# A two-block network on one core: another order of the steps, and no zero products on TensorE

**Profile.** How to read it: one execution, slowest core, us unless ns; L and a number is a source line. 1 busy time by engine, 2 the same in 40 slices (tenths; PEclk the granted TensorE clock), 3 DMA queues, 4 the chain that set the end, 5 groups by cost and what they waited for, 6 DMA issues and landing times.

```text
span 5148.7 us, 54829 instructions
## 1 busy us (share of the span) xinstructions
PE 4193.1 (81%) x18639; PEld 2082.1 (40%) x18669; DVE 4050.5 (79%) x5964; ACT 2378.0 (46%) x4341; POOL 1569.2 (30%) x1036
## 2 busy tenths in 40 slices
PE   3455788888888888888888888888888888887777
PEld 2122434444343444444343444434354444434343
DVE  5486878889788988978787888978798898877522
ACT  1333454544545454554545454454545445454322
POOL 0142424323242423324142332324242332414100
PEclk9677899999999999999999999999999999998887
DMA  1475766767676766768566676766666676767400
GB/s 54 122 173 137 160 161 147 157 148 169 159 169 157 159 160 142 173 150 179 145 157 159 151 159 151 169 158 162 151 158 158 145 174 158 169 150 163 89 19 29
DMA packets 241436, 753.44 MB, mean 146 GB/s; under 512 B 37650, under 2 KB 132659, under 8 KB 171524
## 3 DMA queue, kind: packets, MB, share of 16 engines
q1 hardware_dynamic: 241156, 749.95, 63.0%
HBM read 647.30 MB, written 101.71 MB: 145 GB/s over the span
## 4 chain that ended last, share of the span: by engine, by line
DVE 34%; PE 33%; ACT 10%; issue 9%; DMA 6%; POOL 5%; SPq 2%; another core or an unknown queue 0%; DVEq 0%; ACTq 0%; POOLq 0%
DVE state L1450 8%; DVE u L1445 6%; PE m L978 5%; DVE mt L1538 4%; POOL state L599 4%; DMA state<-dtx_scratch 4%; PE m L950 4%; PE m L990 3%; PE pd L1175 2%; PE y L1042 2%; ACT shared L839 2%; DVE front L1272 2%; SPq L454 2%; DVE front L1387 2%; DVE front L1274 1%
## 5 line engine op out<-in xcount | busy, mean ns | idle before, releaser
L599 POOL TENSOR_TENSOR state<-state,bc 128x1024 f32<-128x1024 f32 x512 | 1205.3, 2355 | 2048.0 <-DVE u L1445 2048.0
L1450 DVE TENSOR_TENSOR_SCAN state<-decay,u 128x1024 f32<-128x1024 f32 x512 | 1168.4, 2282 | 31.2 <-ACT decay L769 21.4
L950 PE MATMUL m<-w_gu,hats_m 128*128 128x480 f32 (+1 forms) x1536 | 698.2, 596 | 78.0 <-DVE front L1363 73.2
L769 ACT ACTIVATE decay<-decay,a_neg 128x511 f32<-128x511 f32 x1024 | 683.1, 714 | 54.5 <-DMA decay<-dt_scratch 54.3
L1445 DVE TENSOR_TENSOR u<-state,bc 128x1024 f32<-128x1024 f32 x512 | 649.6, 1269 | 40.6 <-DMA state<-dtx_scratch 36.3
L978 PE MATMUL m<-w_dn,front 128*128 128x256 f32 (+1 forms) x1536 | 431.8, 427 | 71.3 <-ACT front L705 71.3
L950 PEld LDWEIGHTS m<-w_gu,hats_m 128*128 128x128 f32 x1536 | 291.0, 200 | 423.2 <-issue 253.5
L1042 PE MATMUL y<-state,sel 128*32 128x512 f32 x2048 | 292.7, 645 | 203.3 <-POOL state L599 203.1
L978 PEld LDWEIGHTS m<-w_dn,front 128*128 128x128 f32 (+1 forms) x1536 | 300.4, 208 | 193.1 <-ACT front L705 103.1
L686 ACT ACTIVATE front<-m 128x240 f32<-128x240 f32 (+1 forms) x384 | 139.5, 364 | 395.7 <-PE m L950 377.1
L990 PE MATMUL m<-hats_m,w_in 128*128 128x512 f32 x512 | 287.2, 692 | 33.9 <-DVE front L1404 16.5
(11 more groups left out here) (258 smaller groups left out, 7270.0 us busy)
## 6 DMA issues: line engine op xcount, KB each, us to landing
decay<-dt_scratch SPq DMA_DIRECT2D x256, 1024.0 KB, 7.3
state<-dtx_scratch SPq DMA_DIRECT2D x256, 1024.0 KB, 11.4
qk_scratch<-shared SPq DMA_DIRECT2D x64, 384.0 KB, 3.0
shared<-qk_scratch SPq DMA_DIRECT2D x384, 64.0 KB
kh<-qk_scratch SPq DMA_DIRECT2D x384, 64.0 KB
xs_scratch<-front SPq DMA_DIRECT2D x16, 1024.0 KB, 6.1
dt_scratch<-front SPq DMA_DIRECT2D x256, 64.0 KB, 1.9
dtx_scratch<-hats_m SPq DMA_DIRECT2D x256, 64.0 KB, 1.7
```

Of the source, the lines that this page charges most:

```text
L599: eng.tensor_tensor(st, st, bc[:, 1:2, :].to_broadcast([P, WIDE, L]), ALU.mult).then_inc(scan_pool.sem, scan_pool.step(f"c{r}{h}"))
L769: ins = eng.activation(d, d, ACT.Exp, scale=a_neg[:, g:g + 1])
L950: mm = eng.matmul(f.bank(f"gu{t}{p}")[:, 0:2 * width], f.norm.hat_t[:, k, t * P:(t + 1) * P], w_gu[:, k, 2 * lo:2 * (lo + width)], start=( ...
L1450: eng.tensor_tensor_scan(st, decay[:, n % ND, h * WIDE * L:(h + 1) * WIDE * L], u[:, :], 0.0, ALU.mult, ALU.add).then_inc(scan_dve.sem, sc ...
```

**Timings so far.**

| what | before |
|---|---|
| median time of 3 runs | 5151.92 us |
| profiled execution, its own time | 5150.52 us |
| its span in the profile | 5148.7 us |
| VectorE busy | 4050.5 us (79%) |
| TensorE busy (products) | 4193.1 us (81%) |
| ScalarE busy | 2378.0 us (46%) |
| GpSimd busy | 1569.2 us (30%) |
| DMA, share of 16 engines and rate | 63.0%, 146 GB/s |
| mean granted clock of TensorE | 0.908 |
| last product of the last scan (GpSimd) ends | 4832.2 us |

**Reference program.**

```python
x = x + 0.5 * ffn4(LN(x))   # gate, up, down: 256 -> 704 -> 256, every operand quantised to FP4 in blocks of 16
x = x + mamba(LN(x))        # W_in, causal convolution, silu, W_x, softplus dt, scan over 512 rows, W_out
x = x + 0.5 * ffn4(LN(x))   # the same weights as the first
x = x + 0.5 * lora(LN(x))   # base product plus 8 rank-8 experts, softmax router
x = x + attention(LN(x))    # 16 heads of 16, causal, alibi bias
x = x + 0.5 * lora(LN(x))   # the same weights as above

# the scan of mamba: 512 inner channels x 16 states for each batch
h = exp(dt_t[..., None] * A) * h + (dt_t * x_t)[..., None] * B_t[:, None, :]
y = einsum('bds,bs->bd', h, C_t)
```

**Modification.** The order of the parts in a step of the first thread becomes: first FFN of batch n, second FFN of batch n-2, head of batch n. The residual stream has five buffers instead of four. The pace gives way to a table for each engine and thread with one time for each step (PE_PLAN, DVE_PLAN, ACT_PLAN, POOL_PLAN, SP_PLAN), with a period of 273.0609. All zero products and their matrix go. The replicated B and C of the scan are loaded under a semaphore each, in the first round rather than ahead of it; B's load waits only for VectorE's last product of the scan before. The load of `skip` moves to round 1. The scratch for dynamic DMA is set to 1024 bytes. The arithmetic on the data stays.

The core of the diff (the tables, some 200 lines, are cut to a line each):

```diff
-NU, ND, NX = 3, 2, 4
+NU, ND, NX = 3, 2, 5
-        zero16 = sb("zero16", [P, P], BF16)
-        WORK = [(w, n) for step in range(B + LAG) for w, n in (("back", step - LAG), ("front", step), ("head", step)) if 0 <= n < B]
+        WORK = [(w, n) for step in range(B + LAG) for w, n in (("front", step), ("back", step - LAG), ("head", step)) if 0 <= n < B]
-        bc_saved, bc_loaded = sem("bc_saved"), sem("bc_loaded")
+        bc_saved, bc_loaded = sem("bc_saved"), [sem(f"bc_loaded{w}") for w in range(2)]
-        PERIOD = 298.94
-        FRONT_PACE = (2.8, 5.6, 20.9, 31.3, 41.1, 54.7, 55.1, 57.3, 62.6, 82.7, 84.7, 87.1, 94.6, 98.1, 105.9, 112, 117.8, 118.3,
...
-        SCAN_PACE = (273.6, 295.5, 309.3, 323.5, 333.5, 339.5, 340.3, 353, 361.4, 363.4, 383.7, 383.8, 395.6, 414.9, 417.5, 424.8,
...
-                     558.8, 559.3, 567.4, 567.8, 569.2, 575, 612.5, 613.1)
-        BACK_PACE = (705.5, 710.4, 713.1, 730.7, 732, 741.8, 744.9, 747.4, 754.9, 772.7, 783, 804.7, 817, 817.5, 817.9, 824,
...
-                     953.6, 954.3, 955.8, 979.6, 1003.8, 1010.4, 1013.5, 1034.9)
+        PERIOD = 273.0609
+        DVE_PLAN = (
+            {0: -116.1432, 6: -109.4888, 11: -104.0545, 21.2: -91.285, 22.2: -79.42, 23.2: -90.5199, 24.5: -82.5345, 27.8: -77.3845,
...
+            {13: 174.6455, 14.15: 182.0343, 17.5: 158.359, 18.65: 183.9935, 24: 161.3436, 25.15: 176.1458, 28.5: 196.1134, 29.65: 198.3655,
...
+        ACT_PLAN = (
...
+            {9.5: 176.0194, 10.3: 161.702, 11.1: 177.893, 11.9: 168.7783, 20.5: 170.6724, 21.3: 144.2486, 22.1: 154.7176, 22.9: 183.8679,
...
+             163.5: 394.8322, 164.3: 382.5221, 165.1: 392.1596, 165.9: 380.6767, 174.5: 421.8045, 175.3: 417.6006, 176.1: 389.5278,
+             176.9: 410.0667, 198: 440.4636, 203: 445.3371},
+            {5: 727.0719, 9: 735.5667, 12: 697.922, 16: 739.8549, 19: 748.9077, 21: 754.2012, 29: 758.3281, 33: 759.9529, 35: 764.8357,
...
+             143: 990.4071, 147: 996.6051, 150: 1007.9008, 152: 1005.6032})
+        SP_PLAN = (
...
+             85.35: 861.4542, 94.15: 899.9407, 102.95: 912.8563, 154: 1009.3898})
-                for w, at in (("back", 0), ("front", FFN_US), ("head", 2 * FFN_US)):
+                for w, at in (("front", 0), ("back", FFN_US), ("head", 2 * FFN_US)):
-            def paced(thread, length, pace, steps=B):
-                grid = np.linspace(0, length, len(pace))
+            def planned(thread, n, steps=B):
                 for i in range(steps):
+                    at = min(plan[n].values())
                     for t in thread(i):
-                        yield PERIOD * i + np.interp(t, grid, pace)
+                        at = plan[n].get(round(t, 3), at)
+                        yield PERIOD * i + at
-            weave(paced(first, 2 * FFN_US + HEAD_US, FRONT_PACE, B + LAG), paced(second, SCAN_US, SCAN_PACE), paced(third, BACK_US, BACK_PACE))
+            weave(planned(first, 0, B + LAG), planned(second, 1), planned(third, 2))
@@ sync
-                yield 0
-                if i:
-                    eng.wait_ge(scan_pool.sem, scan_pool.after(i - 1, f"c{ROUNDS - 1}{PARTS - 1}"))
-                eng.wait_ge(bc_saved, 16 * (i + 1))
-                for w in range(2):
+                def load_bc(w):
+                    if i and w == 0:
+                        eng.wait_ge(scan_dve.sem, scan_dve.after(i - 1, f"u{ROUNDS - 1}{PARTS - 1}"))
+                    if i and w == 1:
+                        eng.wait_ge(scan_pool.sem, scan_pool.after(i - 1, f"c{ROUNDS - 1}{PARTS - 1}"))
+                    eng.wait_ge(bc_saved, 16 * (i + 1))
...
+                                  ).then_inc(bc_loaded[w], 16)
...
                 for r in range(ROUNDS):
...
                     yield ROUND_AT(r) - 10.9
+                    if r == 0:
+                        load_bc(0)
...
+                    if r == 0:
+                        yield ROUND_AT(r) - 8
+                        load_bc(1)
+                    if r == 1:
+                        yield ROUND_AT(r) - 8
+                        load_skip()
@@ tensor
-            mine = {"y": False, "pd": False}
-
-            def keep(site):
-
-                bank = Y if mine["y"] else PD if mine["pd"] else None
-                for _ in range(KEEP.get(site, 0) if bank is not None else 0):
-                    eng.matmul(bank[:, :].rearrange("p (o l) -> p o l", o=L // P), zero16[:, :],
-                               minus16[:, :].rearrange("p (o l) -> p o l", o=1).to_broadcast([P, L // P, P]),
-                               start=False, stop=False, skip_group_check=True)
...
-                keep(f"{own} x")
...
-                        keep(f"{own} gu{t}{p}")
...
-                    keep(f"sum{r}")
@@ kernel
-    nc = _bacc.Bacc("TRN2", target_bir_lowering=False, num_devices=1)
+    nc = _bacc.Bacc("TRN2", target_bir_lowering=False, num_devices=1, dynamic_dma_scratch_size=1024)
```

More of the change, by code:

```diff
@@ L345, in build @@
         HEAD_US, SCAN_US = 60, ROUND_AT(ROUNDS) + 26
-        KEEP = {"a": 1, "back gu22": 5, "e230": 5, "lora0 x": 10, "s012": 3, "s122": 3, "s131": 3, "s230": 21, "sum1": 2, "sum10": 3,
-                "sum11": 3, "sum12": 2, "sum2": 2, "sum3": 5, "sum6": 2, "sum7": 3, "sum9": 4}
-        PERIOD = 298.94
-        FRONT_PACE = (2.8, 5.6, 20.9, 31.3, 41.1, 54.7, 55.1, 57.3, 62.6, 82.7, 84.7, 87.1, 94.6, 98.1, 105.9, 112, 117.8, 118.3,
-                      139.7, 148.3, 152.4, 170.9, 174.1, 186, 197.2, 207.7, 211.6, 215.4, 221.4, 223, 225.8, 234.2, 239.5, 253.7,
-                      265.5, 270.3, 274.5, 283.4, 293.2, 293.9)
-        SCAN_PACE = (273.6, 295.5, 309.3, 323.5, 333.5, 339.5, 340.3, 353, 361.4, 363.4, 383.7, 383.8, 395.6, 414.9, 417.5, 424.8,
-                     430.4, 432.8, 444.3, 444.3, 451.2, 451.5, 466.3, 476.4, 482.2, 492.2, 504.2, 509.2, 513.7, 514, 541, 547.1,
-                     558.8, 559.3, 567.4, 567.8, 569.2, 575, 612.5, 613.1)
-        BACK_PACE = (705.5, 710.4, 713.1, 730.7, 732, 741.8, 744.9, 747.4, 754.9, 772.7, 783, 804.7, 817, 817.5, 817.9, 824,
-                     835.9, 836.7, 837.5, 849, 856.4, 861, 866.6, 882.2, 888.9, 890.3, 892.8, 917.2, 918.6, 919.7, 921.4, 926.6,
-                     953.6, 954.3, 955.8, 979.6, 1003.8, 1010.4, 1013.5, 1034.9)
+        PERIOD = 273.0609
+        PE_PLAN = (
[30 rows of a table added]
+        DVE_PLAN = (
[25 rows of a table added]
+        ACT_PLAN = (
[30 rows of a table added]
+        POOL_PLAN = (
[7 rows of a table added]
+        SP_PLAN = (
[9 rows of a table added]
         def GROUP_AT(k):
@@ L368, in heads, with run @@
             return att_bank[event][:, 0:n * width].rearrange("p (g l) -> p g l", g=n)
-        def run(eng, ffn, head, scan, lora, attention):
+        def run(plan, ffn, head, scan, lora, attention):
             def first(step):
-                for w, at in (("back", 0), ("front", FFN_US), ("head", 2 * FFN_US)):
+                for w, at in (("front", 0), ("back", FFN_US), ("head", 2 * FFN_US)):
                     n = step - LAG if w == "back" else step
@@ L468, in load_gate, with load_skip @@
                     eng.dma_start(gate[:, n % 2, :], gz_scratch[i, c]).then_inc(gate_loaded[n % 2], 16)
-                yield 0
-                if i:
-                    eng.wait_ge(scan_pool.sem, scan_pool.after(i - 1, f"c{ROUNDS - 1}{PARTS - 1}"))
-                eng.wait_ge(bc_saved, 16 * (i + 1))
-                for w in range(2):
-                    eng.dma_start(bc[:, w, :], bc_scratch[i, w * NS:(w + 1) * NS].rearrange("s (o l) -> s o l", o=1).to_broadcast([NS, E8, L])
[L476 to L480, removed]
+                def load_bc(w):
[4 more added lines that the diff above has]
+                    eng.wait_ge(bc_saved, 16 * (i + 1))
+                    eng.dma_start(bc[:, w, :], bc_scratch[i, w * NS:(w + 1) * NS].rearrange("s (o l) -> s o l", o=1).to_broadcast([NS, E8, L])
+                                  ).then_inc(bc_loaded[w], 16)
+                def load_skip():
+                    if i:
+                        eng.wait_ge(scan_pe.sem, scan_pe.after(i - 1, f"o{T - 1}"))
+                    eng.wait_ge(xs_saved, 16 * (i + 1))
+                    eng.dma_start(skip[:, :, :], xs_scratch[i]).then_inc(skip_loaded, 16)
                 for r in range(ROUNDS):
@@ L546, in attention @@
                         load_set(j + 2)
-            run(eng, ffn, head, scan, lora, attention)
+            run(SP_PLAN, ffn, head, scan, lora, attention)
             eng.wait_ge(stored, 16 * B)
@@ L557, in _ @@
             eng.memset(one_row[:, :], 1.0)
-            eng.memset(zero16[:, :], 0.0)
             eng.memset(gm[:, :, :], 1.0)
@@ L595, in scan @@
                         if r == 0 and h == 0:
-                            eng.wait_ge(bc_loaded, 32 * (i + 1))
+                            eng.wait_ge(bc_loaded[1], 16 * (i + 1))
                         m = r * PARTS + h + 1
@@ L606, in attention @@
                 yield from rstd(nr, q)
```

(44 more changed lines are left out.)

**Outcome.** Change in run time: -3.7%.

The kernel after takes 4966.35 us (median of 4 runs, 4959.48 to 4974.96), the kernel before 5154.77 us beside it. The ratio is 0.9634, with a 95% interval of 0.961 to 0.9658: 188 us, or 3.7%, are gained.

The account below looks back on a forecast made before the run. No engine is full; VectorE is tightest, losing time in small waits that step order decides. 5152 - 294 (fifteen shorter periods) + 107 (longer end) = 4965 us; predicted 4960 us, between 4850 and 5090 us.

Parts of the forecast that it names:

- The period: Middle of the run: a batch falls from 292.7 to the plan's 273.1 us, gaining 294 us over fifteen periods.
- The longer end: Behind the last scan: the plan's end grows from 422 to 565 us; three quarters of 143 us, 107 us, given back.
- What bounds the kernel: Middle of the run: VectorE is tightest, busy 248 us per batch; its idle time falls from 45 to 25 us.
- TensorE's own work: Per batch at the present clock: about 233 us, from 253 us busy with 20 us of zero products taken off.
- The transfers: DMA: 159 GB/s at a share of 0.69 before; the new period wants 0.74, which fits.
- The clock: TensorE without zero products: clock falls from 0.94 to 0.81-0.83, period stays near 292 us, about 5250 us; slower given 0.10.
- The steps: VectorE's many small waits for ScalarE and TensorE over three interleaved threads: a loss decided by step order; no separate size.

**Why the prediction was right.**

The main cause of the gain is that the engines' lists are put in another order; the loads of B and C, now apart and at another place in SyncE's list, hold a fifth of it. The two kernels that have no zero products show it: in the old form 5174.6 us, in the new one 4966.4 us, 208 us apart, with the same number of VectorE and ScalarE instructions and the same bytes moved. The removal of the zero products is no cause by itself: with them taken out of the old order the kernel is 20 us slower, and with them put into the new order it is 82 us slower. So with them in both, the rest of the change gains 107 us, and their removal pays only on top of the new order.

- The period. The prediction took the 273.1 us of the plan (the tables of times by which the lists are merged at build time) as what the chip would reach, from 292.7 us in the middle of the run, and added up 15 x 19.6 = 294 us. Right as a sum, and partly by luck. While all three threads are at work a batch takes 276.1 us, 3 us more than the plan, and took 295.1 us before: 19.0 us less, 285 us over 15 periods. The first and the last period shrank by more, 34.3 and 30.5 us, and the prediction had no term for that. In both the new order has less to do beside the scan: the third thread's first norm now starts at 722 us, behind the first period, where it started at 560 us, and the last store of a head at 4297 us, ahead of the last period, where it stood at 4596 us, inside it. In all it is 311 us.
- The longer end. The prediction scaled the plan's extra 143 us by three quarters and gave back 107 us. Right: from the last scan product to the end it was 316.5 us (5148.7 - 4832.2) and is 428.7 us (4969.9 - 4541.2), 112 us more (109 us counted from the last scan's residual). Seven norms of the third thread follow that product where four did.
- The start. The prediction had no term for it. The first scan's residual comes 22.6 us later (455.9 against 433.3 us). This missing term and the 17 us by which the gain over the periods was too small nearly cancel. Added up, the terms as measured make 179 us, the distance of the two profiled executions; the sum of the prediction made 187 us, and the medians are 188 us apart. That the sum of 4965 us lies within 2 us of the median of 4966 us is thus luck; its three parts were off by 17, 2 to 5 and 23 us.
- What bounds the kernel. VectorE was named the tightest engine, with 25 us idle per batch left by the plan. Right in kind: from 1500 to 4500 us it is busy 2662 of 3000 us, which leaves 31 us idle in a batch of 275 us by the prediction's way of counting. TensorE's own work was put at 233 us per batch, the zero products simply taken off. It is 233 us in the kernel after (2539 / 3000 x 275.1), but with the zero products taken out of the old order it was 243 us, so that subtraction did not hold by itself.
- The transfers. A DMA share of 0.74 was asked for and held to fit. They fit, at a lower share than worked out: 0.70 with 169 GB/s.
- The clock. As the strongest way to lose, the prediction had the granted clock fall from 0.94 to the 0.81 to 0.83 of thin stretches, and the period stay near 292 us. It did fall, but in the full part of the run only to 0.91 (0.92 without the zero products in the old order, 0.92 with them in the new order), and the period did not stay. In the thin parts it fell further: from 0.81 to 0.73 between 300 and 600 us, and from 0.80 to 0.75 behind the last scan. With the zero products in the new order the clock behind the last scan is back at 0.80, and that end is 6.5 us shorter. The page "TensorE: Matmul & The Clock Gate" of the Trainium skill (Part 1, What's actually happening) says that activity releases the throttle. By that rule, the trace agrees in the rough: the clock is 0.75 at the end, where TensorE is busy 324 of 428 us, and 0.91 in the middle, where it is busy 2539 of 3000 us. The busy share alone does not give the clock: the kernel with one averaged pace of 40 points is busy 2087 of 3000 us at 0.80.
- The steps. "A loss that an order of steps decides" was an argument from many small waits. The runs bear it out: the plan's own times, averaged over the engines into one pace for all, made the same work take 6515 us with 40 points and 6926 us with one rising curve through all steps.

One part of the change the prediction did not price at all: the split load of B and C. With it undone alone the kernel took 5009.7 us, so about 38 us of the gain hang on it. What the traces show is SyncE's list: joined, the loads hold it in one wait of up to 8.4 us at each of 15 scan starts where the split ones hold it twice for at most 3.7 us, and VectorE waits 38.9 us in ten batches for the stores of the gate that it did not wait for with the loads apart.

What stays open is how the other 170 us of the 208 are shared among the order of the FFNs, the times for each engine, the later load of skip and the DMA scratch of 1024 bytes; none of these was changed alone in a kernel with times made for it. The swap of the FFNs with the old pace moved to suit took 6419 us, which tells only that it needs an order made for it. The fifth buffer belongs to the new order: by the plan SyncE issues the load of the next batch at -71.6 us of a step, and with four buffers that load would wait for a store that the plan puts at +190 us, behind it in the same list. Nor was a good pace looked for that all engines share with the new order of the FFNs.

**What to carry to other kernels.**

Where several threads of work are woven into in-order lists and no engine is full, look for the gain in the lists, and judge a schedule by its period times the number of batches, plus what the deeper pipeline adds at the end. Here that sum came within 2 us of the time, but only because errors of 17 and 23 us cancelled: count the start and the first and last period too, where the pipeline is not full. An order has to be made for its own set of steps: fillers, a swap and averaged times carried over to an order for which they were not made cost between 82 and 1960 us here. Treat the engine that only issues transfers as one of the lists, since a wait in it holds up the stores behind it too.

**What the runs showed of the hardware.**

One VectorE instruction (a rounding step of the quantiser, with two inputs in SBUF) took up to 3.3 times its usual time in the kernel before and not after (shortest/median/longest in ns). Before:

```profile
L1272 DVE SCALAR_TENSOR_TENSOR front<-front x160: 866/893/2961, 80.7 to 4935.4; 128x704 f32<-128x704 f32 x128, 128x1024 f32<-128x1024 f32 x32
```

After:

```profile
L1334 DVE SCALAR_TENSOR_TENSOR front<-front x160: 865/893/1226, 80.6 to 4698.7; 128x704 f32<-128x704 f32 x128, 128x1024 f32<-128x1024 f32 x32
```

The timeline of the kernel before has one such case:

```profile
1503.35 2.34 POOL L599 TENSOR_TENSOR state<-state,bc 128x1024 f32<-128x1024 f32 x1 [4.17 <-DVE u L1445]
```

```profile
1503.50 2.94 DVE L1272 SCALAR_TENSOR_TENSOR front<-front 128x704 f32<-128x704 f32 x1 [0.23 <-ACT front L692]
```

VectorE's instruction begins 0.15 us behind GpSimd's product and ends 0.75 us behind its end, so it seems to do most of its 0.89 us only once the other is over. "SBUF — State Buffer" of the Trainium skill (SBUF: two separate sides) says that a VectorE instruction with two SBUF inputs and a GpSimd instruction that reads SBUF contend for a shared pair of ports, which whichever starts first holds for its whole length. This case agrees, with 2.94 us in place of 0.89 us in the one pair of instructions looked at. The mean fell from 1118 to 962 ns for 160 instructions, 25 us of the 31 us by which VectorE's busy time fell. Its longest, 1.2 us, is the usual time of its wider form, so the two no longer meet at this step; elsewhere they still do, as the product u takes 1.23 us in the median and up to 3.06 us after. That this is a part of the gain is argued, not shown, as no run changed it alone. It cannot be a large one: 25 us of busy time stand against 311 us over the periods, and the kernel with the averaged pace of 40 points has a mean of 961 ns too and takes 6515 us.

In the full part of the run the zero products did little for the clock (0.94 with them and 0.92 without in the old order, 0.92 and 0.91 in the new one, 1500 to 4500 us). Where TensorE has less to do they did more: behind the last scan the clock is 0.80 with them and 0.75 without, in both orders, and between 300 and 600 us 0.81 and 0.77 in the old order, 0.76 and 0.73 in the new one. They took TensorE 313 us (order before) and 283 us (order after) of busy time, and with them the end is 6.5 us shorter in the new order and 0.6 us longer in the old one.
